# An expert stage written as 32 steps, and a local attention stage that starts with its own layer norm and weights

## The diff under test

The layer norm ahead of the local stage becomes part of it: its statistics and the normed rows are computed at the head of the stage's own VectorE and GpSimd programs, tile by tile, and its unused transpose goes. The local attention's weights are issued first, the shared attention's behind them, and the wait for the latter moves to the end of the stage. In the experts, the router, the biases of all experts and the weights of the first two are loaded during the layer norm before. The loop of rounds is unrolled into 32 steps (expert by group) in which the hidden chunks of the next step always come ahead of the output of the present one. The gates are computed beside the first steps, and the biases are added in steps 3 to 6. ScalarE makes the high half by a copy of the float32 Gelu in place of a second Gelu, and VectorE takes the split of the rows over from GpSimd.

```diff
 # local stage
-            with nc.allow_non_contiguous_dma(...):
-                for dst, src in loads:
-                    sp.dma_start(dst, src).then_inc(loaded, 16)
-            if loads:
-                sp.wait_ge(loaded, 16 * len(loads))
...
             attention_weights(slice(0, 1))
+            with nc.allow_non_contiguous_dma(...):
+                for dst, src in loads:
+                    sp.dma_start(dst, src).then_inc(loaded, 16)
...
+            sp.wait_ge(loaded, 16 * len(loads))
 # its VectorE program
+            for t in range(NT):
+                nc.vector.bn_stats(stats0[:, t, :], x[:, t, :]).then_inc(stats0_done, 1)
+            for t in range(NT):
+                dve.wait_ge(stats0_done, t + 1)
+                nc.vector.bn_aggr(mv0[:, t, :], stats0[:, t, :]).then_inc(mv0_done, 1)
+            dve.wait_ge(mv0_done, NT)
+            for t in range(NT):
+                if t % QG == 0:
+                    dve.wait_ge(rstd0_done, t // QG + 1)
+                nc.vector.tensor_scalar(xf[:, t, :], x[:, t, :], mv0[:, t, 0:1], rstd0[:, t:t + 1], ALU.subtract, ALU.mult).then_inc(xn_done, 1)
             dve.wait_ge(w_in, 64)
             for n in range(6):
                 table(n)
 # experts, TensorE
-            pe.wait_ge(x_split, 4)
-            with pe.Fori(0, EXPERTS // 2) as i:
-                pe.wait_ge(w_split, i * 4 + 2)
-                hidden(i, 0, 0)
-                for n in range(2):
-                    for g in range(GROUPS):
-                        if g + 1 < GROUPS:
-                            hidden(i, n, g + 1)
-                        elif n == 0:
-                            pe.wait_ge(w_split, i * 4 + 4)
-                            hidden(i, 1, 0)
-                        output(i, n, g)
+            hidden(0)
+            for s in range(STEPS):
+                g = bias_group(s)
+                if g is not None and g < GROUPS - 1:
+                    turn_gates(g)
+                if s + 1 < STEPS:
+                    hidden(s + 1)
+                if g == GROUPS - 1:
+                    turn_gates(g)
+                if g is not None:
+                    biases(g)
+                output(s)
 # experts, ScalarE
-                            nc.scalar.activation(hf[c][:], ps[:, c, :], ACT.Gelu, bias=b1[n][:, c:c + 1], scale=1 / W_UNIT)
-                            nc.scalar.activation(hh[g % 2][c][0][:], ps[:, c, :], ACT.Gelu, bias=b1[n][:, c:c + 1], scale=1 / W_UNIT)\
-                                .then_inc(h_out, 1)
+            def gelu(s, c):
+                act.wait_ge(h_ready, FCH * s + c + 1)
+                if s > 0:
+                    act.wait_ge(h_low, FCH * (s - 1) + c + 1)
+                nc.scalar.activation(hf[c][:], ps[:, HID_BANK + c, :], ACT.Gelu, bias=b1[:, s // GROUPS, c:c + 1], scale=1 / W_UNIT)\
+                    .then_inc(h_out, 1)
+            def high(s, c):
+                act.wait_ge(h_out, FCH * s + c + 1)
+                if s > 1:
+                    act.wait_ge(y_ready, s - 1)
+                nc.scalar.activation(h_h[s % 2][c][:], hf[c][:], ACT.Copy).then_inc(h_hi, 1)
...
+                for c in range(FCH):
+                    gelu(s, c)
+                    if c > 0:
+                        high(s, c - 1)
+                high(s, FCH - 1)
+                if s == 1:
+                    act.wait_ge(gap_ready, 1)
+                    nc.scalar.activation(egap[:], gap[:], ACT.Exp).then_inc(egap_ready, 1)
 # experts, VectorE (low(0), low(1) and the gates come before)
+            add(0)
+            for s in range(1, STEPS):
+                if s + 1 < STEPS:
+                    low(s + 1)
+                if bias_group(s) is not None:
+                    add_biases(bias_group(s))
+                add(s)
 # build
-                    layernorm_stage(nc, ps, x, xf, xnT, ident, "ln1")
-                local_stage(nc, "loc", ps, xf, const, ins, {"xpos": xpos}, loads=loads1)
+                local_stage(nc, "loc", ps, x, xf, const, ins, {"xpos": xpos}, loads=loads1)
...
+                loads3 = [(pre["rw"][:], ins["L1_ffn_router_w"]), (pre["rb"][:], ins["L1_ffn_router_b"].partition_broadcast(P)),
+                          (pre["b2"][:], ins["L1_ffn_b2"])]
...
-            experts_stage(nc, "moe", ps, x, xnT, const, ins, out)
+                layernorm_stage(nc, ps, x, xn, xnT, ident, "ln3", loads=loads3)
+            experts_stage(nc, "moe", ps, x, xnT, const, ins, pre, out)
```

More of the change, by code:

```diff
@@ L757, with local_stage @@
 HCH = [(c, min(P, HID - c)) for c in range(0, HID, P)]
-def local_stage(nc, stage, ps, xf, const, ins, rows, loads=()):
+def local_stage(nc, stage, ps, x, xf, const, ins, rows, loads=()):
     LAG_S, LAG_O = 2, 4
@@ L876, in _ @@
             attention_weights(slice(0, 1))
+            with nc.allow_non_contiguous_dma(reason="some are biases, a few KB"):
+                for dst, src in loads:
+                    sp.dma_start(dst, src).then_inc(loaded, 16)
             with sp.Fori(0, LAYERS) as i:
@@ L926, in _ @@
             pool.wait_ge(cleared, 1)
+            for g in range(GROUPS):
+                cols = slice(QG * g, QG * g + QG)
+                pool.wait_ge(mv0_done, QG * g + QG)
+                pool.tensor_tensor(veps0[:, cols], mv0[:, cols, 1], const["eps"][:].to_broadcast([P, QG]), ALU.add).then_inc(veps0_done, 1)
+                pool.wait_ge(veps0_done, g + 1)
+                pool.tensor_tensor(rstd0[:, cols], veps0[:, cols], const["minus_half"][:].to_broadcast([P, QG]), ALU.pow).then_inc(rstd0_done, 1)
             then(pool.memset(mask[:], 0.0))
@@ L1675, with experts_stage @@
 W_UNIT = 64.0
-def experts_stage(nc, stage, ps, x, xnT, const, ins, out):
+def experts_stage(nc, stage, ps, x, xnT, const, ins, pre, out):
     HB = QG * P
+    STEPS = EXPERTS * GROUPS
+    HID_BANK, Y_BANK = 0, 4
+    BIAS_STEP = 3
+    w1, w2, b1, rw, rb, b2 = pre["w1"], pre["w2"], pre["b1"], pre["rw"], pre["rb"], pre["b2"]
     with ExitStack() as ctx:
@@ L1723, in experts_stage, with bias_group, adds_with @@
         g12_ready, hot_ready, hot_weighted, gates_ready = sem("g12_ready"), sem("hot_ready"), sem("hot_weighted"), sem("gates_ready")
[L1724 to L1728, removed]
-        w_scaled, w_hi, w_split = sem("w_scaled"), sem("w_hi"), sem("w_split")
[L1730 to L1734, removed]
+        iota_ready, unit_ready, gates_u_ready = sem("iota_ready"), sem("unit_ready"), sem("gates_u_ready")
+        x_hi, x_split = sem("x_hi"), sem("x_split")
+        w_scaled, w_hi, w_split = sem("w_scaled"), sem("w_hi"), sem("w_split")
+        h_ready, h_out, h_hi, h_low = sem("h_ready"), sem("h_out"), sem("h_hi"), sem("h_low")
+        gT_turned, gT_out, b_ready = sem("gT_turned"), sem("gT_out"), sem("b_ready")
+        y_ready, y_added, stored = sem("y_ready"), sem("y_added"), sem("stored")
+        def bias_group(s):
+            return s - BIAS_STEP if BIAS_STEP <= s < BIAS_STEP + GROUPS else None
+        def adds_with(s):
+            return s + 1 + max(0, min(s - BIAS_STEP + 1, GROUPS))
         block = ctx.enter_context(nc.Block())
@@ L1739, in _ @@
         def _(sp):
[L1740 to L1753, removed]
-                for n in range(2):
-                    sp.wait_ge(h_out, i * (2 * NH) + ((n + 1) * NH + HBANKS))
-                    load(i + 1, n)
+            for e in range(2, EXPERTS):
+                n = e % 2
+                sp.wait_ge(w_split, 2 * (e - 1))
+                sp.dma_start(w1[n][:], ins["L1_ffn_w1"][e]).then_inc(w_in[n], 16)
+                sp.dma_start(w2[n][:], ins["L1_ffn_w2"][e].rearrange("(k p) n -> p k n", p=P)).then_inc(w_in[n], 16)
             for g in range(GROUPS):
-                sp.wait_ge(y_added, (EXPERTS - 1) * GROUPS + g + 1 + YBANKS)
+                sp.wait_ge(y_added, adds_with(STEPS - GROUPS + g))
                 sp.dma_start(out[0, g * HB:(g + 1) * HB, :].rearrange("(t p) c -> p t c", p=P), x[:, QG * g:QG * g + QG, :]).then_inc(stored, 16)
@@ L1763, in _, with hidden @@
         def _(pe):
[L1764 to L1769, removed]
-            for g in range(GROUPS):
-                for m in range(QG):
-                    mm = nc.tensor.transpose(ps[0:EXPERTS, 4 + g, m * P:(m + 1) * P], gates[:, QG * g + m, :], const["ident"][:])
+            def hidden(s):
+                e, g = divmod(s, GROUPS)
+                tokens = slice(g * HB, (g + 1) * HB)
+                w_h, w_l = w1_hl[e % 2]
+                if g == 0:
+                    pe.wait_ge(w_split, 2 * e + 1)
+                if e == 0:
+                    pe.wait_ge(x_split, g + 1)
+                for c in range(FCH):
+                    if s > 0:
+                        pe.wait_ge(h_out, FCH * (s - 1) + c + 1)
+                    bank, cols = ps[:, HID_BANK + c, :], slice(c * P, (c + 1) * P)
+                    nc.tensor.matmul(bank, w_h[:, cols], x_h[:, tokens], start=True, stop=False)
+                    nc.tensor.matmul(bank, w_h[:, cols], x_l[:, tokens], start=False, stop=False)
```

(174 more changed lines are left out.)

61 lines of the change are left out of this document (18 added, 43 removed).

## The program it belongs to

```python
x = x + _L0_attn_ref(_layernorm(x), ...)
x = x + _L0_ffn_ref(_layernorm(x), ...)     # local attention, two layers
x = x + _L1_attn_ref(_layernorm(x), ...)    # shared keys and values
x = x + _L1_ffn_ref(_layernorm(x), ...)     # experts

def _layer(x, wqkv, qs, ksc, wo, lg, lb, w1, b1, w2, b2):      # of _L0_ffn_ref
    h = shift_token(x)
    q, k, v = jnp.split(h @ wqkv, 3, axis=-1)                  # then 8 heads of 64
    q, k = rotary_xpos(l2norm(q) * qs, l2norm(k) * ksc)
    x = x + local_attention(q, k, v) @ wo                      # windows of 64
    h = layernorm(shift_token(x)) * lg + lb
    a, g = jnp.split(h @ w1 + b1, 2, axis=-1)
    return x + (a * gelu(g)) @ w2 + b2

def _L1_ffn_ref(x, router_w, router_b, w1, b1, w2, b2):        # 8 experts, 128 -> 512 -> 128
    top_w, sel = jax.lax.top_k(xf @ router_w + router_b, 2)
    gates = softmax(top_w)
    def body(i, acc):
        h = gelu(xf @ w1[i] + b1[i], approximate=False)
        gate_i = sum(gates * (sel == i), axis=-1, keepdims=True)
        return acc + (h @ w2[i] + b2[i]) * gate_i
```

## Where the time went without the edit

| what | value |
|---|---|
| median of 3 runs | 3173.87 us (3171.91 to 3176.34) |
| the profiled execution, its own time | 3166.17 us |
| its span in the profile | 3164.4 us |
| granted TensorE clock over the span | 0.966 |
| busy share: TensorE, VectorE, ScalarE, GpSimd | 89%, 73%, 56%, 66% |
| subtract for the hidden low half, L1895 | 128 of them, 109.3 us, mean 876 ns |
| Gelu into float32, L1840 | 128 of them, 91.6 us, mean 716 ns |
| Gelu into float16, L1841 | 128 of them, 92.2 us, mean 721 ns |

### One profiled run, no edit

How to read it: one execution, slowest core, us unless ns; L and a number is a source line. 1 busy time by engine, 2 the same in 40 slices (tenths; PEclk the granted TensorE clock), 3 DMA queues, 4 the chain that set the end, 5 groups by cost and what they waited for, 6 DMA issues and landing times. The chain is left out here.

```text
span 3164.4 us, 51853 instructions
## 1 busy us (share of the span) xinstructions
PE 2808.9 (89%) x18128; PEld 1337.9 (42%) x18128; DVE 2308.0 (73%) x3127; ACT 1769.3 (56%) x3622; POOL 2074.1 (66%) x1562
## 2 busy tenths in 40 slices
PE   3899889988998758778759999999999999999698
PEld 2445444544454325545523333333333333333466
DVE  4776677767776469579567777777777777777587
ACT  3556665666566358468325555555555555555487
POOL 4788888888888647357236666666666666666332
PEclk8999999999999889899869999999999999999799
DMA  4000000000000031011000000000000000000001
GB/s 88 1 1 1 1 1 1 1 1 1 1 1 1 1 72 32 25 33 31 22 0 1 1 1 1 1 1 1 1 1 1 1 1 1 1 1 1 21 20 27
DMA packets 45811, 31.55 MB, mean 10 GB/s; under 512 B 24654, under 2 KB 38528, under 8 KB 45568
## 3 DMA queue, kind: packets, MB, share of 16 engines
q1 hardware_dynamic: 45568, 28.43, 3.9%
HBM read 17.94 MB, written 1.05 MB: 6 GB/s over the span
## 5 line engine op out<-in xcount | busy, mean ns | idle before, releaser
L1595 POOL TENSOR_TENSOR at_acc_pool<-at_acc_pool,at_pT 128x512 f32<-128x512 f32 x576 | 770.4, 1338 | 382.8 <-ACT at_pT L1468 363.4
L1468 ACT ACTIVATE at_pT<-ps 128x512 f32<-128x512 f32 x1024 | 556.9, 596 | 448.3 <-PE ps L1386 448.3
L627 POOL TENSOR_TENSOR at_acc<-at_acc,at_pT 128x512 f32<-128x512 f32 (+3 forms) x512 | 626.0, 1223 | 140.9 <-ACT at_pT L400 84.1
L1500 DVE TENSOR_REDUCE at_negm<-ps 128x1 f32<-128x2048 f32 x256 | 586.6, 2292 | 139.0 <-PE ps L1367 135.0
L1395 PE MATMUL ps<-at_pT,V 128*64 128x512 f32 x2048 | 495.9, 605 | 0.7 <-ACT at_pT L1468 0.7
L400 ACT ACTIVATE at_pT<-ps 128x512 f32<-128x512 f32 (+3 forms) x640 | 308.1, 535 | 243.7 <-PE ps L241 172.6
L499 DVE TENSOR_REDUCE at_negm<-ps 128x1 f32<-128x128 f32 (+15 forms) x256 | 325.4, 1282 | 102.0 <-PE ps L276 101.9
L1385 PE MATMUL ps<-at_q_hh,k_hl 128*128 128x512 f16 x1024 | 392.3, 383 | 0.6 <-ACT at_pT L1468 0.6
L1386 PE MATMUL ps<-at_q_ml,k_uh 128*128 128x512 f16 x1024 | 389.1, 380 | 0.0
L259 PE MATMUL ps<-at_pT,at_V 128*64 128x512 f32 (+3 forms) x1280 | 282.2, 544 | 0.6 <-ACT at_pT L400 0.6
L274 PE MATMUL ps<-at_k_hh,at_q_hl 128*128 128x512 f16 (+3 forms) x640 | 161.1, 350 | 82.5 <-DVE at_negm L499 81.3
(11 more groups left out here) (251 smaller groups left out, 5664.4 us busy)
## 6 DMA issues: line engine op xcount, KB each, us to landing
loc_vs<-loc_v SPq DMA_DIRECT2D x64, 128.0 KB, 2.3
moe_w<-L_ffn_w SPq DMA_DIRECT2D x16, 256.0 KB, 3.0
loc_wqkv<-L_ffn_wqkv SPq DMA_DIRECT2D x3, 768.0 KB, 5.5
wo<-L_attn_wo SPq DMA_DIRECT2D x2, 512.0 KB, 9.2
wq<-L_attn_Wq SPq DMA_DIRECT2D x2, 512.0 KB, 5.4
WoD<-L_attn_Wo SPq DMA_DIRECT2D x2, 512.0 KB, 5.9
out<-x SPq DMA_DIRECT2D x4, 256.0 KB, 2.3
loc_h<-xf SPq DMA_DIRECT2D x8, 127.0 KB
```

The costliest lines, as they stand in the source:

```text
L627: pool.tensor_tensor(mine[:, cols], first[:, cols], pT[(s + kt) % RING][:, cols], ALU.add).then_inc(added, 1)
L1468: nc.scalar.activation(pT[kt % RING][:], ps[:, ST + kt % 2, :], ACT.Exp).then_inc(probs_ready, 1)
L1500: nc.vector.tensor_reduce(negm[u % 2][:, m:m + 1], ps[:, MX:MX + 4, :].rearrange("p b n -> p (b n)"), AX_X, ALU.max, negate=True).then_inc ...
L1595: pool.tensor_tensor(mine[:], first[:], pT[b][:], ALU.add).then_inc(added["pool"], 1)
```

## On the chip

The edit saved 1.6% of the run time.

The changed kernel took 3116.85 us as the median of 4 runs (3115.16 to 3123.32), beside 3173.57 us for the kernel before in the same session: a ratio of 0.9836, 95% interval 0.9823 to 0.9848, 48 to 56 us less. The profiled execution took 3123.32 us, its span is 3121.6 us and the granted TensorE clock over it 0.968 (0.966 before).

A forecast was written before the change was run, and what follows sets the result against it. The prediction took VectorE and ScalarE as dense in the local stage after its start, and TensorE as full in undisturbed expert steps (5.27 us). 26.3 + 21.5 + 9 - 8 = 49 us gone gave 3125 us, range 3107 to 3148.

The forecast's parts named there:

- Local start: Local stage's start: own weights land before the norm ends, rotary tables start at about 1105.2 us, 26.3 us gone.
- Expert start: Experts, norm to first Gelu: preloaded weights, router about 3.4 us sooner, hidden products directly behind it; 21.5 us gone.
- Steps: Experts' 32 steps: unrolled order closes loop-boundary bubbles, 9 of 15.5 us won; about 4 and about 4 lost.
- The turns and biases in TensorE's stream: Expert steps: gates' turns and biases now in TensorE's stream, about 4 us lost for both at the high clock.
- The gate work and the table changes: Expert steps: VectorE's gate work and two table changes of ScalarE delay early steps, about 4 us lost.
- The feared way to slower: Expert steps: single full-precision buffers stop overlap, 97 us more over 32 steps, near 3231 us; chance of slower 0.03.

The follow-up runs named there:

- either half alone: Kernel before with only the new local stage (norm inside, own weights first): 3144.71 us; with only the new expert stage and its loads in the norm: 3145.45 us.

## Looking back

### Why the prediction was right, and where its terms were off

The change made the kernel 1.64% faster, 48 to 56 us of 3174, where 49 were forecast: 3117 us against 3125, inside the stated range. **The main cause is three waits that went, in two stages.** The first rotary table of the local attention comes 9.81 us behind the start of its norm in place of 36.36; the experts' first Gelu comes 21.17 us behind the start of their norm in place of 43.00; and TensorE, which idled 3.3 us in each 46.4 us round of the expert loop, is busy for 41.8 of 42 us in the new steps. With either half alone the kernel took about 3145 us beside 3169 before.

- **Local start, forecast 26.3 us: right at its place.** The forecast was that the stage's own weights would land before the norm ends and the tables follow it directly. They followed it directly: 26.55 us at the first table. By the stage's final add, however, the length from the norm is 493.9 us on average in the two traces with the old stage and 469.9 in the four with the new one, 24.0 us. So some 2.5 us were given back; the same program spread by 4 us there, and only a part is located. GpSimd's masks now fall beside VectorE's tables and hold the first tile back by 2.83 us. With the masks built ahead of the norm's statistics only 0.84 us came back, because GpSimd's deviations then came 0.97 us later and a small VectorE scaling behind the tables took 0.98 us longer. The shared attention's weights, which the forecast gave about a millisecond, have half of one (issued from 1100.39 us on, first used at 1605.7), and no wait for them shows.
- **Order and merging share it.** The forecast didn't part them. With the shared attention's weights put back in front, inside the merged stage, the table came at 23.96 us: the order is worth 14.15 us, the merging with the norm 12.40. Before, the stage issued its first load 12.8 us behind the start of the norm; merged, it does so as the norm begins.
- **Expert start, forecast 21.5 us: 21.83.** The router began 12.88 us behind the norm's start in place of 16.54, 3.7 us sooner where 3.4 was forecast for its preloaded weights; the hidden products followed its 6.97 us directly.
- **Steps, forecast 9 won and 8 lost: the mechanism right, the sizes off.** From the first Gelu to the span's end 188.9 us became 185.6, 3.3 won where 1 was forecast. Won were 12.4 us: 11.3 at the three places between rounds (3.8 each: 46.4 us a round, 42.7 for eight steps now), and 1.1 behind the last hidden product. The forecast took less, as VectorE's subtracts, slowed beside GpSimd's splits, were to stay a limit. They are still slowed (813 ns on average, 876 before), but with the next hidden product always ahead TensorE doesn't wait for them.
- **Lost were 9.0 us, in other places than forecast.** The turns and biases in TensorE's stream cost more than the 4 us forecast: four steps took 27.9 us from one hidden product at 2957.66 to that at 2985.55, in place of 4 x 5.27, so 6.8 us. The forecast had read the biases' 4.02 us before as a time at the low clock and halved it; but the granted clock there was 0.92, and in a trace where it was 0.50 the same 32 matmuls took 7.1 us. The gate work and the table changes, put at 4 us, aren't to be seen in TensorE's pace. In their place 2.2 us went in the first steps: from the first Gelu to the third step's hidden product 10.5 us passed, 8.3 before. TensorE ran the first step's hidden product at a granted clock of 0.50, in 5.1 us where later ones take 2.6, and waited 1.07 us for a subtract ahead of the first output.
- **What closed the bubbles is the order.** With the hidden product behind the output at the three old round ends, in steps that stayed unrolled, the stretch from the norm to the end grew from 206.8 to 229.9 us; so the loop's branches didn't make the bubbles. With ScalarE's second Gelu put back in place of the copy it was 206.4: the copy isn't needed for it.
- **The feared way to slower**, steps that stop overlapping over the single float32 buffers, did not come: the pace is TensorE's own 5.27 us.

Added up, the traces give 24.0 us for the local stage and 26.9 for the experts (234.0 on average in two traces with the old stage, 207.1 in five with the new one), 50.9 in all. That the forecast's sum of 49 came so near is in part luck: its term for the local stage was 2.3 us too high, that for the steps 2.3 too low. The medians' 56.7 us lies a little above, as the interval's edge does; the kernel before alone moved between 3169.05 and 3173.57 us from session to session, so those last microseconds are not explained by any stage.

The old order costs more in the new kernel (7.2 us a place) than in the loop (3.8), and the traces show most of the difference. From the hidden product behind such a place to the one two steps on, 13.9 us pass in the new kernel at two places and 13.2 at the third, 10.9 in the loop before. At the first place 0.7 of the 3.1 us is a later start of the output: the first subtract comes 2.73 us behind the hidden product and not 2.15, as ScalarE's copy of a chunk stands behind the next chunk's Gelu. The other 2.4 us are the output itself, which ran at a granted clock of 0.50.

What stays open: the rest of the 2.5 us given back in the local stage; and what decides whether the clock falls at such a place, since with the old loop it stayed at 1.00 behind gaps of 1.5 to 1.7 us in one trace and fell behind gaps of 1.6 and 1.5 us in another.

### What to carry to other kernels

At a stage's start, look for the engine that idles until a transfer lands, and at what was queued ahead of that transfer: here reordering one queue and letting a norm hide the loads paid 26 us at the first table and 24 by the stage's end. Loading the router's weights ahead and moving gates and biases out from in front of the first product paid 22, of which 6.8 came back where the gates' turns and the biases now run among the steps. In a pipeline that is bound by TensorE, keep one step's independent product ahead everywhere, at the seams of a loop too; helper engines that need less than TensorE's step then stop mattering, and making one faster, as the copy in place of a second Gelu did (some 0.63 us a pass in place of 0.71), buys nothing. Compare a change by the lengths of its stages between fixed events over several traces, and look at the granted clock beside them: the lengths of one program agreed to 0.3 to 4 us, and the 4 us in the old expert stage came with more of it at the low clock. A time read at an unknown clock must not be scaled to another: the biases' 4.02 us, halved as if measured at the low clock, was already near the fast one.

### What the runs showed of the hardware

- **A short stall can cost twice.** After TensorE had stood for 3.5 us, the 48 matmuls behind it ran at a granted clock of 0.50, the 1.2 GHz level, and took 5.1 us where the same output takes 2.7 at 2.4 GHz. Shorter gaps went either way: in the trace of the old loop in the kernel before, with gaps of 0.94 and 1.54 to 1.72 us at the three round ends, the clock stayed at 1.00; with the same loop and the new local stage it fell at two of the three, behind gaps of 1.63 and 1.48 us, and the outputs took 4.3 us.
- **A mask select of GpSimd took 5.04 us beside VectorE's tables, and 0.28 to 0.29 us beside its statistics.** It ran from 1108.27 to 1113.31, just the stretch of VectorE's six table products, each with two inputs in SBUF; the subtracts, too, stretch from 0.69 to 1.5 us beside GpSimd's splits. The Trainium skill, page "SBUF — State Buffer", section "SBUF: two separate sides", calls the port pair that the two engines share "an exclusive lock, not a bandwidth split", for VectorE's operations with two SBUF inputs against a GpSimd operation that reads SBUF; the traces agree with a lock, the select's end at 1113.31 falling 0.14 us behind the last table's end. The profile, whose spans on GpSimd are rough, puts the select's start 0.14 us ahead of the first table's.
- **Two table changes of ScalarE cost only their loads.** Around the one Exp between two steps, the last copy ended at 2945.97 and the next Gelu began at 2948.80: 2.83 us for two loads of 1.28 us and the Exp of 0.21, and TensorE's pace didn't show it: two hidden products around it started at 2946.50 and 2951.77, 5.27 us apart.
